# SyncE's load order around the second layer's first blocks of a two-layer graph kernel

## The diff under test

The function `first1` goes. Ahead of the loop SyncE now loads features and masks of blocks 0 and 1 and the raw features of slot 0, then two kept one-hots, then stores the table; next come the table rows of blocks 0 and 1, and behind them the other kept one-hots and what was left of the slots (raw features, and block 2's features, masks and table rows). For passes after the first, `last1` loads masks and table rows of all three slots once it has moved the offsets. The loop's code has no test for the last pass. Ahead of the output store SyncE waits for these loads as well.

```diff
@@ -539,20 +539,6 @@
                              hoh_d[bass.ds(b, 1), k, :, 0:KEPT[k] * HI].rearrange("o p n -> (o p) n")
                              ).then_inc(z.kept_in[k], 16)
 
-            def first1(r):
-                z = L[1]
-                sp.wait_ge(z.offs_in, r * 16 + 16)
-                sp.sem_inc(s_sp_waits, 1)
-                sp.wait_ge(z.mask_out, r * 144 + 144)
-                sp.sem_inc(s_sp_waits, 1)
-                for i in range(U):
-                    load_masks(i, r * NB + i, i)
-
-                sp.wait_ge(s_ytabh, (C // 2 + 1) * 16)
-                sp.wait_ge(s_ytabl, (C // 2 + 1) * 16)
-                for i in range(U):
-                    load_table(i, i)
-
             def step1(b, n, i, left):
 
 
@@ -586,18 +572,29 @@
 
             def last1(r):
 
-                sp.wait_ge(L[1].p_ready, r * GR * NJ + (GR * NJ + GR))
+                z = L[1]
+                sp.wait_ge(z.p_ready, r * GR * NJ + (GR * NJ + GR))
                 sp.sem_inc(s_sp_waits, 1)
                 move_offsets(r + 2)
+                sp.wait_ge(z.offs_in, r * 16 + 32)
+                sp.sem_inc(s_sp_waits, 1)
+                sp.wait_ge(z.mask_out, r * 144 + 288)
+                sp.sem_inc(s_sp_waits, 1)
+                for i in range(U):
+                    load_masks(i, (r + 1) * NB + i, i)
+                    load_table(i, i)
 
             for i in range(U):
                 load_raw(i, None, i)
             for i in range(2):
                 load_nodes(i, i, i)
             move_offsets(1)
-            for i in range(U):
+            for i in range(2):
                 load_edges(i, i)
-                load_raw(U + i, U + i, i)
+            load_raw(U, U, 0)
+            sp.wait_ge(L[1].mask_out, 144)
+            for i in range(2):
+                load_masks(i, i, i)
 
             for k in range(2):
                 load_kept(0, 0, k)
@@ -608,15 +605,25 @@
                 sp.wait_ge(s_yh, u + 1)
                 sp.dma_start(bass.AP(ytab_d.tensor, row * NTP * C, [[POS * C, NP], [NTP * C, rows], [1, POS * C]]),
                              ytab[:, row:row + rows, :, :].rearrange("p k n c -> p k (n c)")).then_inc(s_ytabh, 16)
+            sp.wait_ge(s_ones, U * 16)
+            sp.wait_ge(s_pats, 32)
+            sp.wait_ge(L[1].offs_in, 16)
+            sp.wait_ge(s_ready1, 1)
+
+            sp.wait_ge(s_ytabh, (C // 2 + 1) * 16)
+            sp.wait_ge(s_ytabl, (C // 2 + 1) * 16)
+            for i in range(2):
+                load_table(i, i)
             sp.wait_ge(s_yp, C // 2 + 1)
             for k in range(2, NK):
                 load_kept(0, 0, k)
-            sp.wait_ge(s_ones, U * 16)
-            sp.wait_ge(s_pats, 32)
-            sp.wait_ge(s_ready1, 1)
+            load_raw(U + 1, U + 1, 1)
+            load_edges(2, 2)
+            load_masks(2, 2, 2)
+            load_table(2, 2)
+            load_raw(U + 2, U + 2, 2)
             cnt = passes(sp, L[1])
             with sp.Fori(0, cnt) as r:
-                first1(r)
                 each_block1(r)
                 last1(r)
             for i in range(U):
@@ -632,6 +639,11 @@
                 sp.sem_inc(s_sp_waits, 1)
             sp.wait_ge(L[1].offs_in, cnt * 16 + 16)
             sp.sem_inc(s_sp_waits, 1)
+            for i in range(U):
+                sp.wait_ge(L[1].mask_in[i], cnt * (NJ * 16) + 16)
+                sp.sem_inc(s_sp_waits, 1)
+                sp.wait_ge(L[1].win_in[i], cnt * (NJ * 32) + 32)
+                sp.sem_inc(s_sp_waits, 1)
             sp.wait_ge(s_y, 1)
             sp.dma_start(out[0:96 * S, :].rearrange("(p s) c -> p s c", s=S), y[0:96, :, :]).then_inc(s_out, 16)
             sp.dma_start(out[96 * S:97 * S, :].rearrange("(p s) c -> p s c", s=S), y[96:97, :, :]).then_inc(s_out, 16)
```

## The program it belongs to

```python
xr, xc = x[src], x[dst]
msg0 = einsum('eu,ev,uvw->ew', xr, xc, W_tp)
x = layernorm(x + zeros.at[src].add(msg0) @ weight.T + bias0)
mats = (edge_attr @ kern + bias1).reshape(E, 16, 16)
msg1 = einsum('eij,ej->ei', mats, x[dst])
x = layernorm(x + segment_sum(msg1, src))
```

## Baseline

| what | value |
|---|---|
| time, median of 3 runs | 822.13 us (820.49 to 823.6) |
| profiled execution, its own time | 815.37 us |
| profiled execution, span in the trace | 813.4 us |
| PE / DVE / ACT busy, share of span | 89% / 91% / 84% |
| granted TensorE clock, mean | 0.967 of full speed |
| second layer's first matmul on messages (L1334) | 419.0 us |
| first store of the output (L636) | 810.85 us |

### Profiler output for the unedited kernel

One profiled execution on the slowest core, in us unless ns is written; L12 is line 12 of the kernel. 1 busy time (PEld: TensorE's weight loads), 2 busy tenths in 40 slices (PEclk: granted clock), 3 DMA queues, 4 the chain that ended last, 5 costly groups with the idle time before them and its releaser, 6 DMA issues.

```text
span 813.4 us, 21319 instructions
## 1 busy us (share of the span) xinstructions
PE 723.4 (89%) x5172; PEld 433.9 (53%) x5173; DVE 738.5 (91%) x1697; ACT 681.8 (84%) x1166; POOL 31.9 (4%) x55
## 2 busy tenths in 40 slices
PE   4599999999999999992529999999999999999984
PEld 4465555555555555551515565555655555565552
DVE  7999999999999999988719999999999999999995
ACT  4499999999999999970518998888988989889772
POOL 2410000000000000010300000000000000000010
PEclk9999999999999999996858999999999999999998
DMA  4666667767666666741834777667667777667757
GB/s 130 205 215 238 221 233 229 248 225 246 236 229 230 230 231 240 238 130 30 244 92 114 181 174 176 181 170 181 170 177 179 176 181 173 177 183 177 178 146 201
DMA packets 99133, 154.80 MB, mean 190 GB/s; under 512 B 21193, under 2 KB 87806, under 8 KB 99107
## 3 DMA queue, kind: packets, MB, share of 16 engines
q1 hardware_dynamic: 97026, 148.83, 62.9%
q0 software_dynamic: 1840, 5.63, 2.4%
q10 hardware_dynamic: 240, 0.04, 0.0%
HBM read 94.93 MB, written 48.64 MB: 177 GB/s over the span
## 4 chain that ended last, share of the span: by engine, by line
PE 23%; DVE 15%; DMA 7%; issue 5%; ACT 5%; SPq 3%; ACTq 1%; DVEq 0%
PE ps L1345 16%; DMA hoh<-one_hots_kept 6%; PE ps L1334 4%; DVE reg L1208 4%; DVE reg L1213 2%; DVE vst L1079 2%; DVE hoh L1073 2%; PE ps L1407 2%; ACT reg L783 2%; ACT habs L760 2%; DVE vst L1172 1%; DVE yq L1176 1%; SPq L609 1%; ACT hoh L770 1%; DVE msg L1216 1%
## 5 line engine op out<-in xcount | busy, mean ns | idle before, releaser
L1345 PE MATMUL ps<-hoh,vst 125*128 125x392 f16 x3300 | 579.5, 330 | 28.5 <-DVE vst L1079 21.4
L1345 PEld LDWEIGHTS ps<-hoh,vst 125*128 125x128 f16 x3300 | 309.6, 98 | 269.3 <-DVE vst L1079 44.5
L760 ACT ACTIVATE habs<-iota_hi,nodes 125x392 f32<-125x392 f16 x594 | 342.2, 628 | 2.6 <-DVE nodes L1061 2.3
L770 ACT ACTIVATE hoh<-habs 125x784 f16<-125x784 f32 (+1 forms) x330 | 261.5, 793 | 0.0
L1073 DVE TENSOR_SCALAR hoh<-iota_hi,nodes 125x392 f16<-125x392 f16 x726 | 194.7, 312 | 0.0
L1079 DVE TENSOR_TENSOR vst<-mpart,nodes 125x1280 f16<-125x1280 f16 x165 | 134.6, 816 | 0.0
L1079 DVE TENSOR_TENSOR vst<-gparts,nodes 125x1280 f16<-125x1280 f16 x165 | 134.3, 814 | 0.0
L1334 PE MATMUL ps<-ywin,est 59*128 x825 | 85.2, 224 | 22.9 <-issue 22.9
L1208 DVE TENSOR_TENSOR reg<-ps,reg 125x960 f32<-125x960 f32 x66 | 65.4, 990 | 33.5 <-ACT reg L783 32.4
L1334 PEld LDWEIGHTS ps<-ywin,est 59*128 59x128 f16 x825 | 62.9, 94 | 57.4 <-issue 44.3
L783 ACT COPY reg<-ps 125x960 f32<-125x960 f32 x66 | 53.3, 808 | 23.1 <-PE ps L1334 22.8
(11 more groups left out here) (181 smaller groups left out, 278.0 us busy)
## 6 DMA issues: line engine op xcount, KB each, us to landing
hoh<-one_hots_kept SPq DMA_DIRECT2D x170, 196.0 KB, 5.3
one_hots_kept<-hoh SPq DMA_DIRECT2D x165, 196.0 KB, 4.0
reg<-dst_scratch SPq DMA_DIRECT2D x35, 781.2 KB, 4.2
est<-eparts SPq DMA_DIRECT2D x108, 97.7 KB, 3.7
raw<-in_edge_dram SPq DMA_DIRECT2D x39, 195.3 KB, 6.0
nodes<-nodes_kept SPq DMA_DIRECT2D x35, 212.5 KB, 4.0
nodes_kept<-nodes SPq DMA_DIRECT2D x33, 212.5 KB, 4.5
efr<-in_edge_dram SPq DMA_DIRECT2D x35, 195.3 KB
```

The costliest lines, as they stand in the source:

```text
L760: ins = nc.scalar.activation(habs[:, c, a, :], iota_hi[:], ACT.Abs, bias=hi8[:, i, t:t + 1], scale=-1.0)
L770: nc.scalar.activation(hoh[:, k, first:first + m, :], habs[:, c, 0:m, :], ACT.Relu, bias=1.0, scale=-1.0).then_inc(z.hoh_act, 1)
L1345: ins = nc.tensor.matmul(acc, vst[:, k, a, g, :], hoh[:, k, a, :], start=False, stop=False, skip_group_check=True)
```

## Timing with the edit

The edit cost 0.97% of the run time.

| | before | after |
|---|---|---|
| time, median of 4 runs | 821.31 us (819.85 to 823.6) | 830.05 us (827.32 to 830.43) |
| ratio | 1 | 1.0097, 95% interval 1.0063 to 1.013 |
| profiled execution, own time (span) | 815.37 us (813.4) | 830.39 us (828.3) |
| last table store issued by SyncE | 404.78 | 402.71 |
| first load of table rows issued | 411.28 | 408.62 |

The ratio stands for 8.0 us more (0.0097 x 821.31), with an interval of 5.2 to 10.7. The two profiled executions lie 15 us apart, because that of before was quicker than all of its timed runs; so the profiles are read here for where the time goes, and the ratio for how much.

A forecast was written before the change was run, and what follows sets the result against it. The prediction took SyncE's order of issue to bound the second layer's start, and added loads to lengthen the kernel's end. It summed 822.1 - 5 + 9 to about 826 us, with a range of 822.0 to 830.0.

The forecast's parts named there:

- A loop without a test for the last pass loads for nothing, and the output waits for it: Kernel's end: last1 loads masks and tables of three unused blocks; the output store waits for them, 9 us more.
- SyncE issues the nine loads at the end in 6.4 us: Kernel's end: some 6.4 us of issue between offsets' read and output, from 408.9 to 415.3 for the same nine DMAs.
- Then the last table's landing, 3 to 5.3 us: Kernel's end, after the nine loads' issue: the last table lands in 3 to 5.3 us before the output store.
- the 9 us in the sum: Kernel's end: issue and landing put the output at about 820 instead of 810, or 9 us more.
- The start of the second layer comes 5 us sooner: Second layer's start: earlier table loads shift the rest of the layer by about -5 us, from -3 to -7.
- as said (2): Second layer's start: with less issue ahead, the table stores should end some 2 us sooner.
- not 4.9: Second layer's start: first table load at about 406.4 instead of 411.28, 4.9 us earlier.
- the 5.3 left as they were: Second layer's start: landing of the first table rows, left at 5.30 us.
- The strongest way to the other side: Start and end: stores drain at once, tail's tables land in 2 us; -7 meets +7.5, time stays 822.5; no separate chance.

## Afterwards

### Why the prediction had the direction and missed half of the size

**The main cause.** The change made the kernel slower, 1.0097 (1.0063 to 1.013), through the loads of masks and table rows that it adds at the end of the pass loop. There is one pass, so they fetch what nobody uses, and the output store waits for them: 6.5 us for their issue and 7.8 us for their landing. It goes out 14.2 us behind the last vector operation (811.15 to 825.38), where it followed within 0.03 us before. With those loads alone added to the old kernel it took 11.7 us more (8.1 to 15.4); with the new order alone and no such loads it took 5.6 us less (3.0 to 8.0). The prediction said 4 us slower, 826.0 us, as 5 us won at the start and 9 lost at the end; the measured 830.05 lies above that by as much again, at the upper edge of the range of 822.0 to 830.0.

**A loop without a test for the last pass loads for nothing, and the output waits for it.** Right, and read from the code together with two rows: in the kernel before the offsets' read at 808.09 stood just ahead of the output store at 810.85, so whatever was hung behind it had no slack to hide in.

**SyncE issues the nine loads at the end in 6.4 us.** Right: 6.5 us (811.08 to 817.59). The start of it was put at 810 and came at 811.08.

**Then the last table's landing, 3 to 5.3 us.** This is the term that failed: it took 7.8 us (817.59 to 825.38). Its lower bound of 3 us rests on no row, and the 9 us in the sum are from the low half of what its own terms give (8.6 to 10.9, from 810 to the old output store at 810.85). The 5.3 us were the landing of the table rows of the first of three slots (a slot holds one block) at the second layer's start, taken as if it held for the last one too. But these landings are mostly drain, and the end has to wait for the last of three. The trace has about 50 GB/s at a DMA share of 0.12 to 0.13, two engines of 16, for most of these microseconds, so three slots stand in line. Leaving out all table rows let the output follow 4.1 us behind the last vector operation, not 14.2; leaving out two of three slots took 2.9 us a slot from the stretch between the first load and the output. And the same bytes cut into 32, 2 and 16 rows landed 2.5 us behind the last issue, with the output 3.8 us sooner, though three loads more had to be issued. The last two sizes are from the traces; the timed ratio of the kernel with the cut rows, 1.0088 (1.0063 to 1.0113), doesn't differ from the change's.

The Trainium skill has the rule in "DMA: Bandwidth & Descriptors", in the section "Why a DMA increments its semaphore by 16 and not by 1": a load issued by SyncE runs on the largest number of engines up to 16 that divides both sides' outermost dimension (the first that is not 1). By that rule 34 rows run on 2 engines and 32 on 16, and the traces agree: 0.13 of 16 engines with 34 rows, and no such plateau with 32. The hint was there before the change: 211 KB in 5.3 us is 40 GB/s, while the profile's mean over the span is 190 GB/s.

**The start of the second layer comes 5 us sooner.** By the times this held: the new order alone gave 5.6 us (3.0 to 8.0). By its steps it did not, and that the number came out is luck as far as they go. The table stores' issue ended 2.1 us sooner, as said (2). But the first table load came 2.7 us sooner, not 4.9. The prediction named the wait for the stores to land, but left 3.6 us for all between their issue and the first table load (402.8 to 406.4), and it took 5.9 (402.71 to 408.62): SyncE stood 4.7 us for the landing, a wait that had been hidden behind kept and mask loads. The rows then took 6.1 us, not the 5.3 left as they were; why is not shown. TensorE's first matmul on messages came 1.5 us sooner in this pair of profiles. Counted from SyncE's first feature load for the second layer, it comes 37.8 and 38.0 us behind it in the two kernels with the old order and 34.4 to 36.3 us in the five with the new order and the first table loads uncut, 35.7 on average: 2.2 us sooner. What else the timed 5.6 us holds stays open, and the whole change leaves about as much unplaced: 14.2 us at the end less 2.2 at the start would be 12, and the time has 8.0 (5.2 to 10.7). From the first block to the last (ScalarE's first copy in each), the second layer took from 362.4 to 366.7 us over these seven, though their loops are the same, so a single pair of profiles can't show it. The three longest, 365.8 to 366.7, are the three with all slots' table loads at the end; whether that is chance is not shown.

**The strongest way to the other side,** stores that drain at once and tables that land in 2 us on idle queues, was named and did not come about: the queues were idle, and still the tables landed 7.8 us behind the last issue, for being on two engines.

### What to carry to other kernels

A load for the next round that is moved to the end of a loop body also runs after the last round: look for what the end of the program then waits for, and price it by issue and by drain. Before a landing time is used as a latency, divide its bytes by it; where the rate is a small part of what the DMA reaches elsewhere, read the DMA share. Loads in flight together may then queue up instead of overlapping, as here, and a landing measured on the first of them doesn't price the last. Removing issue ahead of a load helps only down to the next wait in the same queue; ask which one was hidden behind what is removed.

### What the runs showed of the hardware that was not expected

A load of 34 rows of 4,320 bytes moved at about 52 GB/s with no other transfer beside it, at a DMA share of 0.13; with the same bytes cut into 32 and 2 rows, the last rows landed 2.5 us behind the last issue instead of 7.8. By the rule of the Trainium skill ("DMA: Bandwidth & Descriptors", the section named above) the shape picks the number of engines, and two rows more than 32 took fourteen of 16 away.
